# Two grouped convolutions with group norms: weight column sums by a matmul, statistics sums on the full array, rotated layer-0 additions

## What was changed

The weights' column sums come from two matmuls with a matrix of ones at step 9 and a copy by ScalarE, ahead of the matmuls that make the constant row, where VectorE made them behind it; that copy's slot in PSUM is new. The statistics' sums are matmuls of 128 rows by 128 columns: two for layer 0 and two for layer 1 (one of these with 64 rows), where there were eight and six of a quarter each, begun and ended apart around the far neighbours and layer 0. The two-channel addition of layer 0 stands at steps 2, 5, 8 and 11 in place of 1, 4, 7 and 10, and the single one at 0, 3, 6 and 9. VectorE sums the gain rows at step 7 in place of 5, and makes layer 1's variance ahead of step 9's addition.

```diff
             def add_conv0(n):
-                channels = 2 if n % 3 == 1 else 1
+                channels = 2 if n % 3 == 2 else 1
...
+                    if i == 9 and exists(v - 1):
+                        variance(1, v - 1)
-                    if i % 3 > 0 and exists(v):
+                    if i % 3 != 1 and exists(v):
                         add_conv0(n)
...
-                    if i == 5 and exists(v - 1):
+                    if i == 7 and exists(v - 1):
                         sum_gain(v - 1)
-                    if i == (7 if v > 0 else 1) and rows_group(v - 1) is not None:
-                        sum_w0(rows_group(v - 1))
...
-                    if i == 9 and exists(v - 1):
-                        variance(1, v - 1)
@@ layer0(n)
-                    pe.wait_ge(w0_summed, u // 2 + 1)
+                    pe.wait_ge(rows_placed[u // 2 % 2], 64 * (u // 4 + 1))
                 if n >= 3:
-                    pe.wait_ge(x1_done, n // 3 * 2 - 1 if n % 3 < 2 else n // 3 * 2)
+                    pe.wait_ge(x1_done, n // 3 * 2 - 1 if n % 3 == 0 else n // 3 * 2)
@@ begin_sums, end_sums -> add_sums
+            def add_sums(l, u):
+                pe.wait_ge(act_images, act_count[l, u])
+                sums_free((l, u))
+                if l == 0:
+                    first = stat_images(0, u)
+                    pe.wait_ge(squares_done, u + 1)
+                    nc.tensor.matmul(total0, AVG, ST0[u % 2][:, :, 0], start=True, stop=False)
+                    nc.tensor.matmul(total0[:, first:], AVG, ST0[u % 2][:, first:, 1], start=False, stop=True
+                                     ).then_inc(sums_done[0], 2)
+                else:
+                    pe.wait_ge(gain_summed, u + 1)
+                    nc.tensor.matmul(means[1], GAIN_AVG[PART[0]], negative_mean(0, u)[PART[0]], start=True, stop=True
+                                     ).then_inc(sums_done[1], 1)
+                    nc.tensor.matmul(total1[:, :, 0], AVG, ST1[u % 2][:], start=True, stop=True).then_inc(sums_done[1], 1)
+
+            def column_sums(g):
+                pe.wait_ge(w0_loaded[g % 2], 16 * (g // 2 + 1))
+                sums_free((1, 2 * g - 3) if exists(2 * g - 3) else (2, g))
+                columns = sums[:, ROWS_END:COLS_END]
+                nc.tensor.matmul(columns, COLUMNS, W0[g % 2][:, :, 1], start=True, stop=False)
+                nc.tensor.matmul(columns, COLUMNS, W0[g % 2][:, :, 0], start=False, stop=True).then_inc(columns_done, 1)
...
+                    if i == 9 and rows_group(v) is not None:
+                        column_sums(rows_group(v))
                     if i == 9 and exists(v - 1):
-                        begin_sums(1, v - 1)
+                        add_sums(1, v - 1)
+                    if i == 3 and exists(v + 1):
+                        add_sums(0, v + 1)
                     if 0 <= q - 1 < CHANNELS:
                         far_neighbours(q - 1)
                     if exists(v):
                         layer0(n)
-                    if i == 3 and exists(v + 1):
-                        end_sums(0, v + 1)
-                    if i == 9 and exists(v - 1):
-                        end_sums(1, v - 1)
@@ ScalarE
+            def copy_columns(g):
+                act.wait_ge(columns_done, g + 1)
+                if exists(2 * g - 3):
+                    act.wait_ge(sums_done[1], 2 * (2 * g - 2))
+                nc.scalar.activation(W0[g % 2][:, :, OUT], sums[:, ROWS_END:COLS_END], ACT.Copy).then_inc(columns_copied, 1)
...
                     statistics(0, v + 2, range(0, min(5, stat_images(0, v + 2))))
+                if v >= EARLY and rows_group(v) is not None:
+                    copy_columns(rows_group(v))
                 if v >= EARLY and exists(v - 1):
                     mean(1, v - 1)
```

More of the change, by code:

```diff
@@ L44 @@
 ROWS_END = CONST + PAIRS * OUT
+COLS_END = ROWS_END + CG
 F32 = mybir.dt.float32
@@ L81, in residual_convs @@
         SHIFT = [[sb(f"SHIFT{l}_{k}", [128, ACT_NORM]) for k in range(2)] for l in range(2)]
-        MARKS = sb("MARKS", [128, 2 * OUT + 1])
-        AVG, GAIN_AVG = (MARKS[:, k * OUT:(k + 1) * OUT] for k in range(2))
-        TINY = MARKS[:, 2 * OUT:]
+        MARKS = sb("MARKS", [128, 3 * 128 + 1])
+        AVG, GAIN_AVG, COLUMNS = (MARKS[:, k * 128:(k + 1) * 128] for k in range(3))
+        TINY = MARKS[:, 3 * 128:]
         SKIP = sb("SKIP", [128, 4, CG, V], mybir.dt.bfloat16)
@@ L107, in residual_convs @@
         gain_summed = sem("gain_summed")
-        sums_begun = [sem(f"sums_begun{s}") for s in range(2)]
-        sums_done = [[sem(f"sums{l}_done{s}") for s in range(2)] for l in range(2)]
+        sums_done = [sem(f"sums{l}_done") for l in range(2)]
         msq_ready = [sem(f"msq{l}_ready") for l in range(2)]
@@ L123, in residual_convs @@
         rows_copied = sem("rows_copied")
-        w0_summed = sem("w0_summed")
+        columns_done = sem("columns_done")
+        columns_copied = sem("columns_copied")
         rows_placed = [sem(f"rows_placed{k}") for k in range(2)]
@@ L153, in residual_convs @@
         sums_before = dict(zip(sums_order[1:], sums_order))
-        sums_place = {lu: k for k, lu in enumerate(lu for lu in sums_order if lu[0] < 2)}
         act_order = [(l, u, b) for v in PHASES for l, u in ((1, v - 1), (0, v + 2))
@@ L207, in place_rows @@
                     for row in (ONE, SIDE + ONE):
-                        sp.dma_start(W0[g % 2][row:row + 1, t * PAIRS:(t + 1) * PAIRS, 0:OUT],
+                        sp.dma_start(W0[g % 2][row:row + 1, t * PAIRS:(t + 1) * PAIRS, 1:OUT + 1],
                                      ROWS[t * SIDE + OUT:t * SIDE + OUT + 1]).then_inc(rows_placed[g % 2], 16)
@@ L267, in statistics @@
                         if u >= 2:
-                            for s in range(2):
-                                dve.wait_ge(sums_done[0][s], u - 1)
+                            dve.wait_ge(sums_done[0], 2 * (u - 1))
                             was = stat_images(0, u - 2)
@@ L280, in sum_gain @@
                                         ).then_inc(gain_summed, 1)
[L282 to L285, removed]
             def variance(l, u):
@@ L422, in sums_free @@
                     pe.wait_ge(rows_copied if l == 2 else var_ready[l], u + 1)
-            def begin_sums(l, u):
+            def add_sums(l, u):
                 pe.wait_ge(act_images, act_count[l, u])
@@ L466, in constant_rows @@
                 else:
-                    pe.wait_ge(w0_loaded[g % 2], 16 * (g // 2 + 1))
+                    pe.wait_ge(columns_copied, g + 1)
                     sums_free((2, g))
@@ L471, in constant_rows @@
                         rows, c, at = PART[1 - t if second else t], t * PAIRS + m, CONST + m * OUT
-                        last = nc.tensor.matmul(sums[BOTH[t], at:at + OUT], W0[g % 2][rows, c, 1:OUT + 2], W0[g % 2][rows, c, 0:OUT],
+                        last = nc.tensor.matmul(sums[BOTH[t], at:at + OUT], W0[g % 2][rows, c, 1:OUT + 2], W0[g % 2][rows, c, 1:OUT + 1],
                                                 start=True, stop=True)
@@ L486, in _ @@
                         centre(q)
-                    if i == 3 and exists(v + 1):
-                        begin_sums(0, v + 1)
                     if i == 11 and rows_group(v) is not None:
@@ L522, in statistics @@
                         if u >= 2:
-                            for s in range(2):
-                                act.wait_ge(sums_done[l][s], u - 1)
+                            act.wait_ge(sums_done[l], 2 * (u - 1))
                     x = X[u % NX][:, :, b, :]
@@ L541, in mean @@
             def mean(l, u):
-                for s in range(2):
-                    act.wait_ge(sums_done[l][s], u + 1)
+                act.wait_ge(sums_done[l], 2 * (u + 1))
                 if l == 0 and u >= 3:
-                    for s in range(2):
-                        act.wait_ge(sums_done[1][s], u - 2)
+                    act.wait_ge(sums_done[1], 2 * (u - 2))
                 if l == 1 and u >= 2:
@@ L583, in place_rows @@
                     for row in (ONE, SIDE + ONE):
-                        act.dma_start(W0[g % 2][row:row + 1, t * PAIRS:(t + 1) * PAIRS, 0:OUT],
+                        act.dma_start(W0[g % 2][row:row + 1, t * PAIRS:(t + 1) * PAIRS, 1:OUT + 1],
                                       ROWS[t * SIDE + OUT:t * SIDE + OUT + 1]).then_inc(rows_placed[g % 2], 16)
@@ L588, in _ @@
             nc.scalar.activation(STD[0][:, 0:1], TINY, ACT.Sqrt, bias=TINY)
+            copy_columns(0)
             copy_rows(0)
@@ L615, in _ @@
                     statistics(1, v - 1, range(12, 16))
+                if 0 <= v < EARLY and rows_group(v) is not None:
+                    copy_columns(rows_group(v))
                 if v < EARLY and exists(v - 1):
@@ L676 @@
     w0[:, :, ONE, :, 1:OUT] = bias.reshape(NGROUP, 1, CG, 1)
-    w0[:, :, ONE, :, 0] = -1.0
+    w0[:, :, ONE, :, 0] = -1.0 / H
```

(19 more changed lines are left out.)

## What the kernel has to compute

```python
# x: (32, 384, 56, 56) float32
def _L0_conv_ref(x, pe, weight, bias):        # weight (C, 1, H, 1): a circular filter over H
    xp = x + pe
    x_cat = jnp.concatenate([xp, xp[:, :, :H - 1, :]], axis=2)
    out = lax.conv_general_dilated(x_cat, weight, window_strides=(1, 1), padding='VALID', ..., feature_group_count=C)
    return out + bias[None, :, None, None]
def _L1_conv_ref(x, k):                       # depthwise 3x3
    return lax.conv_general_dilated(x, k, window_strides=(1, 1), padding=((1, 1), (1, 1)), ..., feature_group_count=C)
def _gn(v, G=32, eps=1e-5):                   # mean and variance over 12 channels x 56 x 56 of an image
    ...
x = x + _L0_conv_ref(_gn(x), L0_conv_pe, L0_conv_weight, L0_conv_bias)
x = x + _L1_conv_ref(_gn(x), L1_conv_k)
```

## Where the time went without the edit

| | |
|---|---|
| median of 3 runs | 1312.84 us |
| profiled execution | 1313.22 us, span 1311.4 us |
| PE busy | 1267.1 us (97%) |
| DVE busy | 1141.7 us (87%) |
| ACT busy | 1142.6 us (87%) |
| POOL busy | 1102.3 us (84%) |
| TensorE clock granted | 0.995 of full speed |

### Profiler output for the unedited kernel

The page is one execution under the profiler, slowest core; times in us unless marked ns, Lnnn a source line. Parts: engine busy times, 40 slices in busy tenths (PEclk is TensorE's granted clock), DMA queues, the critical chain, the costliest instruction groups (busy, mean ns, idle before and its releaser), DMA issues.

```text
span 1311.4 us, 41868 instructions
## 1 busy us (share of the span) xinstructions
PE 1267.1 (97%) x14848; PEld 723.0 (55%) x14848; DVE 1141.7 (87%) x1921; ACT 1142.6 (87%) x4644; POOL 1102.3 (84%) x1910
## 2 busy tenths in 40 slices
PE   3699999999999999999999999999999999999998
PEld 1255555555555555555555555555555555555655
DVE  6778999988899899899988889999988998988853
ACT  4679999999999999999999999999999999999740
POOL 1588988988988999898898998989989899988942
PEclk9899999999999999999999999999999999999999
DMA  9469999999999999999999999999999999998433
GB/s 373 149 226 329 324 314 330 323 332 330 328 318 316 330 331 328 332 328 312 331 324 323 328 332 317 323 329 321 331 332 329 317 325 331 327 329 304 178 149 149
DMA packets 123361, 402.67 MB, mean 307 GB/s; under 512 B 15120, under 2 KB 16656, under 8 KB 123152
## 3 DMA queue, kind: packets, MB, share of 16 engines
q1 hardware_dynamic: 123104, 399.99, 87.4%
q10 hardware_dynamic: 48, 0.01, 0.0%
HBM read 220.85 MB, written 176.16 MB: 303 GB/s over the span
## 4 chain that ended last, share of the span: by engine, by line
PE 92%; POOL 3%; DMA 2%; DVE 1%; issue 1%; SPq 0%; ACT 0%; DVEq 0%; POOLq 0%; ACTq 0%
PE conv L390 26%; PE conv L415 22%; PE conv L382 21%; PE conv L398 20%; POOL XN L644 3%; DMA X<-x 2%; PE sums L472 1%; DVE X L322 1%; PE sums L439 1%; PE sums L450 0%; SPq L178 0%; PE sums L432 0%; DVE ST L273 0%; PE sums L455 0%; PE sums L447 0%
## 5 line engine op out<-in xcount | busy, mean ns | idle before, releaser
L644 POOL TENSOR_SCALAR XN<-X,NEG,SCALE 128x336 f32<-128x336 f32 x1776 | 1078.1, 626 | 22.7 <-PE conv L398 22.3
L390 PE MATMUL conv<-XN,W 64*56 64x448 f32 x3072 | 741.9, 541 | 0.1
L415 PE MATMUL conv<-XN,W 64*57 64x448 f32 x3072 | 722.8, 543 | 11.5 <-POOL XN L644 6.2
L382 PE MATMUL conv<-XN,W 64*56 64x448 f32 x3072 | 720.2, 541 | 3.4 <-POOL XN L644 2.8
L398 PE MATMUL conv<-XN,W 64*56 64x432 f32 x3072 | 714.8, 527 | 0.0
L331 DVE TENSOR_TENSOR X<-conv,X 128x896 f32<-128x896 f32 x384 | 415.1, 1081 | 105.2 <-PE conv L398 101.2
L532 ACT ACTIVATE SKIP<-X 128x336 bf16<-128x336 f32 x1024 | 478.1, 471 | 0.0
L322 DVE TENSOR_TENSOR X<-conv,X 128x896 f32<-128x896 f32 (+1 forms) x512 | 424.0, 829 | 8.0 <-PE conv L415 8.0
L415 PEld LDWEIGHTS conv<-XN,W 64*57 64x57 f32 x3072 | 202.4, 128 | 157.9 <-issue 116.0
L273 DVE BATCH_NORM_STATS2 ST<-X 128x6 f32<-128x336 f32 x593 | 264.4, 490 | 26.9 <-DMA X<-x 26.8
L398 PEld LDWEIGHTS conv<-XN,W 64*56 64x56 f32 x3072 | 234.8, 127 | 92.3 <-issue 50.9
(11 more groups left out here) (40 smaller groups left out, 549.3 us busy)
## 6 DMA issues: line engine op xcount, KB each, us to landing
X<-x SPq DMA_DIRECT2D x384, 448.0 KB, 5.4
out<-X SPq DMA_DIRECT2D x384, 448.0 KB, 4.3
W<-w SPq DMA_DIRECT2D x32, 1008.0 KB, 8.7
W<-w SPq DMA_DIRECT2D x32, 354.0 KB, 6.7
GAIN<-X SPq DMA_DIRECT2D x64, 42.0 KB
W<-ROWS SPq DMA_DIRECT2D x124, 1.3 KB
W<-ROWS ACTq DMA_DIRECT2D x4, 1.3 KB
MARKS<-marks SPq DMA_DIRECT2D x1, 57.5 KB, 1.9
```

Source lines behind the costliest of these rows:

```text
L382: nc.tensor.matmul(conv1[q // 2 % 2][LIVE[s], q % 2, 0:N], W1[u // 2 % 2][PART[s], c, 1, :], normalised(1, u)[PART[s], c].rearrange("p b v ...
L390: nc.tensor.matmul(conv1[q // 2 % 2][LIVE[s], q % 2, 0:N], W1[u // 2 % 2][PART[1 - s], c, 2 - 2 * s, :], normalised(1, u)[PART[1 - s], c]. ...
L415: nc.tensor.matmul(conv0[WIDE[s], n % 3, 0:N], W0[u // 2 % 2][PART[s], c, 1:OUT + 1], normalised(0, u)[PART[s], c].rearrange("p b v -> p ( ...
L644: last = nc.gpsimd.tensor_scalar(normalised(l, u)[:, :, b, :], X[u % NX][:, :, b, :], negative_mean(l, u)[:, b:b + 1], SCALE[l][u % 2][:, ...
```

## Expected

The prediction took PE to bound the kernel step by step. Gains of 28 us (25 and 3) less costs of 21 us (16 and 5) made it 7 us faster: 1306 us, range 1285 to 1332.

## Timing with the edit

The edit cost 3.7% of the run time.

The changed kernel took 1363.24 us (median of 6 runs, 1362.04 to 1364.71), the kernel before 1314.30 us (median of 6, 1311.42 to 1316.80): a ratio of 1.0372, 95% interval 1.0354 to 1.0390, or 48.9 us slower. The forecast was 1306 us, 1285 to 1332.

What follows compares the result with a forecast made beforehand.

Steps and rivals of the forecast that it cites:

- PE bounds the kernel step by step: Whole kernel: PE sets the time; layer 0's matmuls start 1.52 us apart in plain steps, 1.69 with statistics sums.
- The stall of step 6: A 1.93 us step loses some 0.4 us to VectorE's late layer-0 addition; most returns in 64 units, about 25 us.
- The rotation and the column sum off VectorE: Additions moved to better-placed steps give about 25 us, the weight column sum leaving VectorE perhaps 3: 28 us gained.
- A stage of full-array sums: Statistics' sums: full matmuls wait for four quarters and load 128 columns; 0.3 us against 0.17, 128 times, about 16 us.
- The column sums cost 5 us: Weights' column sums on PE: two more matmuls with 12 columns each in 32 groups, about 5 us lost.
- The case against: Every full matmul shows its weight load and the quarters' drain, 0.6 us a stage: 1340 us; slower in all 0.30.
- The prediction's estimate of a load: Weight load of a full matmul: 290 ns for 128 columns, estimated from 130 ns for 57; the second in a row shows it.

## Review

### Why the prediction was wrong

The main cause of the outcome is the statistics' sums as matmuls of the full 128 by 128 array. The changed kernel took 1363.2 us against 1314.3; with those sums alone put back as matmuls on quarters of the array it took 1316.1 us. A kernel with only the rotated additions (layer 0's two-channel additions one step later than before, in short the rotation) took 1309.2 us, and putting the sums on the full array made it 1351.1, 42 us more.

- **PE bounds the kernel step by step, and a sum over the steps gives the time.** Held. The mean unit grew from 19.30 to 20.07 us, and 64 times that is the measured 49 us.
- **The stall of step 6 goes.** It went, from 1.93 to 1.51 us, and so did 0.08 us of step 0 and 0.14 of step 10. But the prediction named VectorE's two-channel addition of layer 0 alone as its cause. In the kernel before, GpSimd's tile of normalised images ended 0.05 us ahead of the centre matmul that reads it in 49 of the 56 units from 4 to 59, and layer 0's matmul then followed the centre matmul in 0.80 us, near the 0.75 of a plain step. VectorE's addition stood next in line: with one of 14 images left out of GpSimd's tiles, layer 0's matmul started 0.06 us behind that addition in all 56 units, and the time fell from 1313.6 to 1311.1 us only. The GpSimd timeline of the kernel before, and then the PE row that follows the tile's end at 612.58:

```profile
604.09 8.49 POOL L644 TENSOR_SCALAR XN<-X,NEG,SCALE 128x336 f32<-128x336 f32 x14
```

```profile
612.64 0.59 PE L382 MATMUL conv<-XN,W 64*56 64x448 f32 x2
```

- **The rotation and the column sum off VectorE give 28 us.** Mis-sized: the rotation alone gave 5 us. Without the full-array stages step 6 fell to 1.71 us only, with the centre matmul of the even units again 0.05 us behind GpSimd's tile, and step 0 rose from 1.60 to 1.85. There the rotation made a stall of its own: VectorE's layer-1 addition of step 10 ran late behind the two-channel addition and the statistics of step 8, and the centre matmul of step 0 followed it by 0.06 us in every even unit, 0.44 us later than in the kernel before; a VectorE column sum at step 10 added about 0.2 us. Leaving one of 14 images out of each of GpSimd's tiles moved the wait (1306.1 us) and did not take it away. The changed kernel shows no such stall where its slower steps 3 and 9 give the other engines time; with the sums back on quarters, and no column sum on VectorE, step 0 grew again, from 1.52 to 1.76 us.
- **A stage of full-array sums costs 0.3 us where quarters cost 0.17, 16 us in all.** This is the step that failed. Such a stage cost 0.67 us at step 3 and 0.78 at step 9 (2.17 and 2.28 less 1.50), against 0.19 and 0.14: 1.12 us a unit or 72 us, of which 42 remained once stalls elsewhere had closed. The prediction let one weight load of two show, and named the wait for the four quarters but gave it no time. With one full matmul more in each stage the kernel took 28.4 us more for 128 of them: every one costs PE 0.22 us, whether it streams 48 columns or 16, and at step 3 another 0.23 us a stage come on top.
- **The column sums cost 5 us.** They cost 12: 0.55 us more at step 9 in every second unit, about 18 us, of which step 0, rid of VectorE's column sum, gave some 4 back.
- **The case against, every full matmul showing its weight load and the quarters' drain, 0.6 us a stage and 1340 us, given 30% with all that is slower.** This was the right mechanism, and nearly the right price of a stage; it fell short since it credited the rotation and the column sum with the whole 28 us. Its own terms, 60 less 28 on 1313 us, make 1345 us and not 1340.

What makes a full matmul dear is seen in the trace of the changed kernel. A weight-load record takes 190 ns for 128 columns against 128 to 130 ns for 57, and between full matmuls no convolution runs, where quarter matmuls and their loads go on beside convolutions on the other quarters. Each float32 matmul has two load records; for the first full one they take 0.30 us together, so they start 0.11 us apart, and two times 0.11 us is what a further full matmul costs. In the plain stream a load starts 0.37 us ahead of its matmul, beside the pass before; this one starts at 614.03, 0.01 us ahead, after 0.71 us without any load:

```profile
613.19 0.13 PEld L374 LDWEIGHTS conv<-XN,W 64*56 64x56 f32 x2
614.03 0.30 PEld L422 LDWEIGHTS sums<-ST,MARKS 128*128 128x128 f32 x2 [0.71 <-issue]
```

The prediction's estimate of a load, 290 ns, was too high for one record and by chance right for the two of a matmul, so the error was not in the load's length but in what it hides behind.

The Trainium skill, "TensorE: Matmul & The Clock Gate", section "LDWEIGHTS (loading the stationary operand)", says that a load's time goes by its columns and not by its rows. The trace agrees on the rows (186 ns with 64, 189 to 201 in the groups with 128); from 57 to 128 columns a record's time grows by a factor of 1.5, less than the 2.2 of the columns.

Of the once-a-stage part 0.10 us show as a gap ahead: 0.47 us from the last centre matmul to the first full one (613.57 to 614.04) where convolutions follow in 0.37. The rest comes inside and behind the stage. The Trainium skill, "TensorEngine Tiling (Array Packing)", section "Key Properties", says that a change of tiling mode drains TensorE. The trace agrees with it, in that 0.23 us a stage remain beyond the matmuls, and in step 9, whose two matmuls have 64 and 128 rows: they start 0.32 us apart (603.79 to 604.11), where two of 128 rows start 0.24 and 0.26 us apart (603.25 to 603.49, 614.04 to 614.30), and this stage costs 0.78 us to step 3's 0.67. No run went from quarters to another mode without a matmul of 128 columns, so that the 0.23 us are the drain is argued and not shown.

What stays open is what the rotated additions would bring if nothing else held steps 0 and 6. VectorE's own order of work holds step 0. For step 6 the transfers are a candidate: with the rotation the DMA engines are busy 0.94 of the time between 200 and 1100 us and move 328 GB/s, against 0.94 and 326 in the kernel before and 0.92 and 314 in the changed one. But no run took them alone away.

### What to carry to other kernels

Count a matmul in a kernel that packs the array by quarters not by instructions but by what stops beside it: two full-array matmuls of a few columns cost 0.67 us here, where eight small ones on quarters cost 0.19 us. Before crediting a removed stall, look for every engine that arrives at the same moment; one that ends 0.05 us ahead of the waiting matmul keeps the stall alive. When work is moved on an engine that runs in order, look at what now stands behind it: the two-channel additions left step 6 and, with the statistics, held up the addition that step 0 needs. And work moved earlier is a risk while its input comes by DMA: VectorE's column sum at step 4, where the kernel before had it at step 7, brought 1397.8 us, 89 more than at step 10.

### What the runs showed of the hardware

- A full-array matmul added to such a stage costs the same 0.22 us in float32 with 48 moving columns and with 16, and a stage of two with 12 columns costs as much as one with 48 and 27, 0.67 us.
- Its two weight loads of 128 columns start 0.11 us apart, and the first of a stage starts 0.01 us ahead of its matmul, where those of the convolutions on quarters start 0.37 us ahead, beside running matmuls.
- Two full-width matmuls of 64 and 128 rows start 0.32 us apart, two of 128 rows 0.24 to 0.26 us.
- A load record of 128 weight columns takes 190 ns and one of 57 columns 128 ns, so its time is not in proportion to the columns.
- Fewer instructions were no gain: PE had 1152 matmul records fewer than before and was busy 50.6 us longer.
